# Weight sums on VectorE in two plain gate/up passes, six passes in Strassen's form, both gate-times-up products on GpSimd, and a chain spread over six half groups

## The chip, the cores and the metric

The kernel runs on the 8 cores of one Trainium2 chip. Each core takes two of the 16 sequences (4096 rows of 1024) and runs the same program; no data passes between cores. The metric is the device time of the slowest core in microseconds (us). Engines: TensorE (PE, and PEld for its weight loads), VectorE (DVE), ScalarE (ACT), GpSimd (POOL), SyncE (SP), which only issues transfers, and 16 DMA engines.

## The reference

Two layers, each a "sandwich" of attention and a gated feed-forward block. Cut to what matters:

```
x = x + ln(causal_attention(ln(x), Wq, Wk, Wv))          # layer 0
x = x + ln(ffn(ln(x), w_gate0, w_up0, w_down0))
x = x + ln(window_attention(ln(x), ...))                 # layer 1: only the last 32 positions attend,
x = x + ln(ffn(ln(x), w_gate1, w_up1, w_down1))          # the others get ln of x alone (gamma, beta)

ffn(x): h = silu(x @ w_gate.T / 127) * (x @ w_up.T / 127);  return h @ w_down.T / 127
```

Width 1024, hidden width 3072, weights of the feed-forward blocks are int32 between -127 and 127.

## The kernel before

**Attention (layer 0).** 32 tiles of 128 rows, n = 0..31, one iteration each. PE: transposes of the probabilities of n-1, scores of n, a transpose of a new x tile, `weighted` (probabilities times values) of n-1, values of a later tile, and in every fourth iteration eight query products. VectorE takes row maxima, layer-norm statistics of new x tiles and of the attention output, and a reciprocal root by small instructions (`rsqrt`, three iterations, lines 719 to 731); ScalarE does the exponential, applies the layer norms and copies PSUM out. GpSimd adds the residual (line 1308, two buffers `Y`), then SyncE stores the tile to `xa`.

GpSimd has a second job in these iterations: it prepares the feed-forward weights of both layers for Strassen's form. For each of 48 chunks (128 rows of the hidden width, one layer after the other) it loads the weights with a cast from int32 to bf16 (line 1249), makes four sums and differences (lines 1257 to 1263), and SyncE stores 640 KB to DRAM (`s_gu`, line 1428). `chunks(n)` puts one or two chunks into each iteration up to n = 27. The sums have two output buffers, so a chunk waits for the store of the chunk two before it. 24 raw casts from DRAM to DRAM (line 1267) and five of the layer-1 attention weights (line 1300) lie on the same queue. GpSimd also makes the input sums of pass 0.

**Feed-forward.** Eight passes B = 0..7 of 1024 rows; passes 0 to 3 are layer 0, 4 to 7 are layer 1; `BLOCK` gives the rows of a pass. A pass is `gate_up` and then `down`. `gate_up` goes through 24 groups g, each with 128 hidden units for 1024 rows, as seven products m1 to m7 of 4 matmuls of 512 columns (28 matmuls instead of 32). For one group: ScalarE copies m5 into the buffer `TA_` (line 1129), VectorE adds m2 (`sig`, line 878), then m1 (`tau`, line 886), m7 into `TD_` (line 829) and m6 (line 832); ScalarE copies m3 (line 1135), applies silu to m4 (line 1137) and to `TD_` (line 1096). Two gate-times-up products of 512 columns end the group: `h1` on VectorE (line 836) and `h0` on GpSimd (line 1320). PE waits at m5 for both outputs of two groups before, at m3 for the copy of m5, at m4 for `sig`, at m7 for silu of m4 of the group before, at m6 for the copy of m3. The copy of m5 of group g waits for `h1` of group g-2, the copy of m3 for `h0` of g-2. `down` is 8 row tiles of 48 matmuls, layer norm, residual add on GpSimd (line 1364) and store; meanwhile the inputs of the next pass are loaded, normalised and transposed, and GpSimd makes their Strassen sums.

**Chain.** For the 32 tiles of layer 1 that need no attention, a chain of layer norms runs beside `gate_up` of passes 1, 2, 3, 5 and 6, as steps k; a step treats tile k and ends tile k-1. It starts at half group 11k/2 on VectorE (statistics of both, one root) and one half group later on ScalarE (two applications, lines 1111 and 1116) and GpSimd (times gamma, plus beta, plus residual: lines 1336, 1338 and 1342, in one half group). A pass has 48 half groups.

**Tail.** Window attention for 64 rows, cut into 64 slots, lies inside `gate_up` of pass 4 (`tail_pieces`): each engine runs the slots due after each half group. SyncE loads its weights ahead of that pass's other loads (`tail_inputs`, lines 1536 to 1560).

Each engine runs its own program in the order of the code; waits are on semaphores.

## Time and profile before

| | us |
|---|---|
| median of 3 runs (lowest 3157.41, highest 3407.22) | 3157.65 |
| the profiled execution's own time | 3133.62 |
| span of its slowest core (core 7; the other cores 3107.8 to 3131.0) | 3132.1 |
| PE / VectorE / ScalarE / GpSimd busy in the span | 2581.3 / 1802.3 / 900.9 / 1237.6 |

The profiled execution is shown for core 7. Busy time is that of records; a matmul's record is longer than its share of the array, so a stretch is read by its length and its count, and not by PE's share alone. The granted clock is a mean of the two levels of TensorE, 1.2 and 2.4 GHz, as a share of the upper one.

### The profile page before, as it was taken

Reading aid. Unit: us, or ns where it says so; the run is one execution under the profiler, and the core shown is the slowest. Engines: PE = TensorE matmul, PEld = TensorE weight load, DVE = VectorE, ACT = ScalarE, POOL = GpSimd, SP = SyncE. Lnnn points to the kernel's source line nnn. Section 1 sums busy time; section 2 is a strip of 40 time slices with the busy share of each in tenths; the row PEclk is TensorE's granted clock in tenths of the full one; section 3 lists DMA queues with packets and bytes.
Section 4 is the critical chain, followed back from the end, with each engine's and each line's share of the span. In section 5 each row is a group of like instructions: output and inputs, shape, how many; then the busy total and the mean of one; then the engine's idle time right before and its main releaser. Section 6 shows DMA issues by size and latency. Waiting matters only on the chain.

```text
span 3132.1 us, 42011 instructions; the slowest of 8 cores (3107.8 to 3132.1 us)
## 1 busy us (share of the span) xinstructions
PE 2581.3 (82%) x12512; PEld 1172.2 (37%) x12512; DVE 1802.3 (58%) x3884; ACT 900.9 (29%) x1326; POOL 1237.6 (40%) x844
## 2 busy tenths in 40 slices
PE   6867966861589998898899889677789899899998
PEld 2333432420234433343343334233343344344443
DVE  3256554540435767677767767354467667657554
ACT  2322222320223323323332332234422332332320
POOL 0445556554232345355434534032234425315122
PEclk9979988986889999999999999789999999999999
...
GB/s 169 104 174 152 172 177 195 184 160 176 152 186 188 121 165 161 177 124 165 178 115 168 164 168 120 197 146 76 55 177 148 153 167 149 142 175 116 147 128 81
DMA packets 120989, 475.51 MB, mean 152 GB/s; under 512 B 11488, under 2 KB 13536, under 8 KB 120768
## 3 DMA queue, kind: packets, MB, share of 16 engines
...
q14 instruction: 115, 0.94, 0.1%
...
## 4 chain that ended last, share of the span: by engine, by line
PE 37%; DVE 18%; POOL 13%; DMA 13%; issue 12%; ACT 4%; SPq 1%; DVEq 1%; ACTq 0%; POOLq 0%; another core or an unknown queue 0%
PE PS L466 22%; PE PS L526 11%; DMA s_gu<-A 8%; DVE BNS L707 3%; DVE BNS L704 3%; POOL A L1259 3%; POOL A L1308 2%; DMA A<-xa 2%; DMA A<-s_gu 1%; POOL A L1257 1%; DVE NT L727 1%; DVE NT L729 1%; POOL A L1263 1%; POOL A L1261 1%; POOL A L1336 1%
## 5 line engine op out<-in xcount | busy, mean ns | idle before, releaser
L466 PE MATMUL PS<-A 128*128 128x512 bf16 x5376 | 1255.6, 395 | 173.7 <-ACT A L1129 54.0
L466 PEld LDWEIGHTS PS<-A 128*128 128x128 bf16 x5376 | 533.8, 101 | 877.5 <-issue 319.3
L526 PE MATMUL PS<-A 128*128 128x512 bf16 x3072 | 671.9, 380 | 0.0
L1320 POOL TENSOR_TENSOR A<-A 128x512 bf16<-128x512 f32 x192 | 251.4, 1310 | 818.6 <-ACT A L1096 818.6
L526 PEld LDWEIGHTS PS<-A 128*128 128x128 bf16 x3072 | 299.9, 98 | 357.2 <-issue 2.6
L878 DVE SCALAR_TENSOR_TENSOR A<-PS,A 128x512 f32<-128x512 f32 x192 | 132.6, 691 | 423.1 <-PE PS L466 271.9
L1364 POOL TENSOR_TENSOR A<-A 128x1024 f32<-128x1024 f32 x64 | 150.5, 2351 | 424.4 <-DVE A L916 424.4
L1135 ACT ACTIVATE A<-PS 128x512 f32<-128x512 f32 x192 | 114.2, 595 | 574.3 <-PE PS L466 472.4
L1035 ACT ACTIVATE A<-PS 128x512 bf16<-128x512 f32 (+5 forms) x246 | 175.0, 726 | 349.2 <-PE PS L352 169.7
L836 DVE TENSOR_TENSOR A<-A 128x512 bf16<-128x512 f32 x192 | 214.5, 1117 | 34.6 <-DVE A L832 34.6
L342 PE MATMUL PS<-IDN,A 128*128 128x128 bf16 x768 | 64.4, 237 | 204.8 <-ACT A L1031 203.5
L1129 ACT ACTIVATE A<-PS 128x512 f32<-128x512 f32 x192 | 113.6, 592 | 273.2 <-PE PS L466 262.1
L704 DVE BATCH_NORM_STATS2 BNS<-A 128x6 f32<-128x512 f32 x160 | 109.3, 683 | 136.3 <-DMA A<-xa 94.1
L1031 ACT ACTIVATE A<-A,NB,RS 128x1024 bf16<-128x1024 f32 x96 | 114.9, 1231 | 251.7 <-DVE NB L741 251.7
L364 PE MATMUL PS<-A 128*128 128x512 bf16 x512 | 126.1, 409 | 57.7 <-ACT A L1035 57.7
L829 DVE SCALAR_TENSOR_TENSOR A<-PS,A 128x512 f32<-128x512 f32 x192 | 131.8, 686 | 46.0 <-POOL A L1320 35.4
L1257 POOL TENSOR_TENSOR A<-A 128x512 bf16<-128x512 bf16 x48 | 55.4, 1155 | 253.9 <-DMA s_gu<-A 248.1
L409 PE MATMUL PS<-A 128*128 128x512 bf16 x544 | 144.2, 426 | 0.3 <-issue 0.3
L832 DVE SCALAR_TENSOR_TENSOR A<-PS,A 128x512 f32<-128x512 f32 x192 | 131.9, 687 | 8.6 <-PE PS L466 4.9
L886 DVE SCALAR_TENSOR_TENSOR A<-PS,A 128x512 f32<-128x512 f32 x192 | 131.1, 683 | 9.1 <-PE PS L466 8.0
L342 PEld LDWEIGHTS PS<-IDN,A 128*128 128x128 bf16 x768 | 52.3, 106 | 221.8 <-issue 217.3
L1137 ACT ACTIVATE A<-PS 128x512 f32<-128x512 f32 x192 | 114.3, 595 | 71.6 <-PE PS L466 71.5
...
## 6 DMA issues: line engine op xcount, KB each, us to landing
...
s_gu<-A SPq DMA_DIRECT2D x48, 640.0 KB, 11.0
...
```

The source lines that it names most:

```text
L409: ins = pe.matmul(bank(4 + dh), A[:, PT0(n) + kc * 128:PT0(n) + (kc + 1) * 128], A[:, V0(first + kc) + dh * 512: V0(first + kc) + (dh + 1) ...
L466: ins = pe.matmul(b, A[:, w + cc * 128:w + (cc + 1) * 128], A[:, x + cc * 512:x + (cc + 1) * 512], start=(fresh and cc == 0), stop=(cc == ...
L526: ins = pe.matmul(b, A[:, H0 + hc * 1024 + j * 128: H0 + hc * 1024 + (j + 1) * 128], A[:, WD0 + hc * 1024 + dh * 512: WD0 + hc * 1024 + (d ...
L704: step(dv.bn_stats(BNS[:, 12 * i:12 * i + 6], a))
L829: dv.scalar_tensor_tensor(out=TD_(g), in0=bank(group_bank(g, "m7")), scalar=DQ, in1=TA_(g), op0=ALU.mult, op1=ALU.add).then_inc(S["c_out"], 1)
L832: dv.scalar_tensor_tensor(out=TA_(g), in0=bank(group_bank(g, "m6")), scalar=DQ, in1=TA_(g), op0=ALU.mult, op1=ALU.add).then_inc(S["c_out"], 1)
L836: dv.tensor_tensor(out=A[:, H0 + g * 1024 + 512:H0 + (g + 1) * 1024], in0=TA_(g), in1=TC_(g), op=ALU.mult).then_inc(S["h1"], 1)
L878: dv.scalar_tensor_tensor(out=TA_(g), in0=bank(group_bank(g, "m2")), scalar=DQ, in1=TA_(g), op0=ALU.mult, op1=ALU.add).then_inc(S["sig"], 1)
L886: dv.scalar_tensor_tensor(out=TA_(g), in0=bank(group_bank(g, "m1")), scalar=DQ, in1=TA_(g), op0=ALU.mult, op1=ALU.subtract).then_inc(S["ta ...
L1035: ac.activation(out=dst, in_=src, func=AF.Copy, **kw).then_inc(free_sem(key), 1)
L1320: po.tensor_tensor(out=A[:, H0 + g * 1024:H0 + g * 1024 + 512], in0=TB_(g), in1=TD_(g), op=ALU.mult).then_inc(S["h0"], 1)
L1364: po.tensor_tensor(out=RX(idx), in0=W(idx), in1=RX(idx), op=ALU.add).then_inc(S["radd"], 1)
```

## The change

- The weight sums leave GpSimd and the attention. In the attention GpSimd now casts all raw weights from DRAM to DRAM into `s_gu` (two transfers for each of 24 pieces, half of them the new columns 3584 to 4607), the layer-1 attention weights in between, and adds the residual.
- Passes 0 and 4 (one for each layer) compute gate and up plainly: 48 half groups of 16 matmuls, silu on ScalarE, gate times up on VectorE straight from PSUM. They read the raw weights (two loads of 256 KB for a chunk, four buffers), VectorE makes the four weight sums of each chunk from the same buffers, and SyncE stores them to `s_gu` for the other passes. No input sums are made for these passes; their inputs' successor loads wait for the last store.
- The other six passes keep Strassen's form. `h1` moves from VectorE to GpSimd, ahead of `h0` of the same group.
- The chain: 6, 6, 7, 7 and 6 tiles instead of 8, 7, 8, 6 and 3; one step for every six half groups. VectorE's part is cut in three (statistics of the new tile, of the old tile, then the root), ScalarE applies in the fourth half group, GpSimd multiplies by gamma in the fourth, adds beta in the fifth and the residual in the sixth.
- `normal` uses a root with two iterations in place of three (`scaled_rsqrt`; constants folded into the variances).
- The order of row blocks in layer 0 becomes 0, 2, 1, 3.

The diff, cut to its core:

```diff
-BLOCK = (0, 1, 2, 3, 0, 2, 1, 3)
+ROOT_MAGIC = 1595932665.0
+ROOT_A = 0.12839875321259048
+ROOT_1 = 1.19462228
+ROOT_2 = 0.7567368123864517
+
+
+BLOCK = (0, 2, 1, 3, 0, 2, 1, 3)
+PLAIN = {0: 0, 4: 1}
+FACTORED = {1: 0, 2: 1, 3: 2, 5: 3, 6: 4, 7: 5}
...
-CHAIN = {1: [0, 1, 2, 3, 4, 5, 6, 7], 2: [8, 9, 10, 11, 12, 13, 14], 3: [16, 17, 18, 19, 20, 21, 22, 23],
-         5: [15, 24, 25, 26, 27, 28], 6: [29, 30, 31]}
+CHAIN = {1: [0, 1, 2, 3, 4, 5], 2: [6, 7, 16, 17, 18, 19], 3: [20, 21, 22, 23, 8, 9, 10],
+         5: [11, 12, 13, 14, 15, 24, 25], 6: [26, 27, 28, 29, 30, 31]}
...
+        def GR0(c):
+            return kb((145, 149, 137, 141)[c % 4])
 
         def WOUT0(c):
-            return kb(196 + 5 * (c % 2))
+            return kb(153) if c % 2 == 0 else kb(124)
+
+        def SG(i):
+            return f32(158, 512) if i % 2 == 0 else f32(204, 512)
...
+            def gate_up_plain(B):
+                for q in range(8):
+                    wait_free(pe, ("X", xf_unit(B, q)))
+                for i in range(48):
+                    n, hc, half = 48 * PLAIN[B] + i, i // 2, i % 2
+                    c = 24 * PLAIN[B] + hc
+                    if i >= 3:
+                        pe.wait_ge(S["pair_free"], n - 2)
+                    elif B:
+                        pe.wait_ge(S["down_free"], 8 * B - 2 + i)
+                    elif i == 2:
+                        pe.wait_ge(S["o_apply"], 32)
+                    if half == 0:
+                        pe.wait_ge(S["gr_in%d" % (c % 4)], 32 * (c // 4 + 1))
+                    for sel, sem, low, high in ((0, "gate", 512, 1536), (1, "up", 1024, 0)):
+                        for cc in range(8):
+                            w = GR0(c) + (low + cc * 128 if cc < 4 else high + (cc - 4) * 128)
+                            ins = pe.matmul(bank(2 * (i % 3) + sel), A[:, w:w + 128],
+                                            A[:, XQ0(half) + cc * 512:XQ0(half) + (cc + 1) * 512],
+                                            start=(cc == 0), stop=(cc == 7))
+                        ins.then_inc(S[sem], 1)
...
+            def scaled_rsqrt(v, h, y, t, dst):
+
+                settle()
+                step(dv.tensor_scalar(out=y.bitcast(I32), in0=v.bitcast(I32), scalar1=-0.5, scalar2=ROOT_MAGIC,
+                                      op0=ALU.mult, op1=ALU.add))
+                step(dv.tensor_scalar(out=h, in0=v, scalar1=-0.5, scalar2=None, op0=ALU.mult))
+                settle()
+                for it, c in enumerate((ROOT_1, ROOT_2)):
+                    if v.shape[1] == 1:
+                        step(dv.scalar_tensor_tensor(out=t, in0=y, scalar=h, in1=y, op0=ALU.mult, op1=ALU.mult))
+                    else:
+                        step(dv.tensor_tensor(out=t, in0=y, in1=y, op=ALU.mult))
+                        settle()
+                        step(dv.tensor_tensor(out=t, in0=t, in1=h, op=ALU.mult))
+                    settle()
+                    step(dv.scalar_tensor_tensor(out=dst if it else y, in0=t, scalar=c, in1=y, op0=ALU.add, op1=ALU.mult))
+                    settle()
+
...
+            def chunk_sums(B, hc):
+                c = 24 * PLAIN[B] + hc
+                w, o = GR0(c), WOUT0(c)
+                if hc == 0 and B:
+                    dv.wait_ge(S["xst"], xf_unit(B, 7) + 1)
+                dv.wait_ge(S["gr_in%d" % (c % 4)], 32 * (c // 4 + 1))
+                if c >= 2:
+                    dv.wait_ge(S["wout%d" % (c % 2)], 16 * (c // 2))
+                dv.tensor_tensor(out=A[:, o:o + 512], in0=A[:, w + 512:w + 1024], in1=A[:, w:w + 512], op=ALU.add
+                                 ).then_inc(S["wsum"], 1)
+                dv.tensor_tensor(out=A[:, o + 512:o + 1536], in0=A[:, w + 1024:w + 2048], in1=A[:, w:w + 1024],
+                                 op=ALU.subtract).then_inc(S["wsum"], 1)
+                dv.tensor_tensor(out=A[:, o + 1536:o + 2048], in0=A[:, w + 512:w + 1024], in1=A[:, w + 1024:w + 1536],
+                                 op=ALU.add).then_inc(S["wsum"], 1)
+                dv.tensor_tensor(out=A[:, o + 2048:o + 2560], in0=A[:, w + 1536:w + 2048], in1=A[:, w:w + 512],
+                                 op=ALU.add).then_inc(S["wsum"], 1)
+
+            def gate_up_plain(B):
+                for i in range(48):
+                    n, hc, half = 48 * PLAIN[B] + i, i // 2, i % 2
+                    dv.wait_ge(S["silu"], n + 1)
+                    dv.wait_ge(S["up"], n + 1)
+                    dv.scalar_tensor_tensor(out=A[:, H0 + hc * 1024 + half * 512: H0 + hc * 1024 + (half + 1) * 512],
+                                            in0=bank(2 * (i % 3) + 1), scalar=DQ, in1=SG(i), op0=ALU.mult, op1=ALU.mult
+                                            ).then_inc(S["pair_free"], 1)
+                    if half == 0:
+                        chunk_sums(B, hc)
+                    tail_pieces(B, i)
+
...
                 dv.scalar_tensor_tensor(out=TA_(g), in0=bank(group_bank(g, "m6")), scalar=DQ, in1=TA_(g), op0=ALU.mult,
                                         op1=ALU.add).then_inc(S["c_out"], 1)
-                dv.wait_ge(S["c_out"], 2 * (ch + 1))
-                dv.wait_ge(S["s21"], ch + 1)
-                dv.tensor_tensor(out=A[:, H0 + g * 1024 + 512:H0 + (g + 1) * 1024], in0=TA_(g), in1=TC_(g), op=ALU.mult
-                                 ).then_inc(S["h1"], 1)
...
             def chain_step(B, i):
                 chain = CHAIN.get(B, [])
-                for k in range(len(chain) + 1):
-                    if not chain or i != chain_at(k):
-                        continue
+                k, part = divmod(i, 6)
+                if not chain or k > len(chain) or part > 2:
+                    return
+                if part == 0 and k < len(chain):
+                    c = C_OF[chain[k]]
+                    settle()
+                    dv.wait_ge(S["cx_in%d" % (k % 3)], 16 * C_NTH[c])
+                    bn(0, CX(c)[:, 0:512], CX(c)[:, 512:1024])
+                if part == 1 and k:
+                    d = C_OF[chain[k - 1]]
+                    settle()
+                    dv.wait_ge(S["c_bet"], d + 1)
+                    bn(1, CW(d)[:, 0:512], CW(d)[:, 512:1024])
+                if part == 2:
                     keys = []
                     settle()
                     if k < len(chain):
-                        c = C_OF[chain[k]]
...
+            def gate_up_plain(B):
+                for i in range(48):
+                    n = 48 * PLAIN[B] + i
+                    ac.wait_ge(S["gate"], n + 1)
+                    if i >= 2:
+                        ac.wait_ge(S["pair_free"], n - 1)
+                    ac.activation(out=SG(i), in_=bank(2 * (i % 3)), func=AF.Silu, scale=DQ).then_inc(S["silu"], 1)
+                    tail_pieces(B, i)
+
...
             def cast_raw(l, i):
-                po.dma_start(out=s_gu[l][i * 256:(i + 1) * 256, 0:1024], in_=gu[l][i * 256:(i + 1) * 256, 0:1024]
-                             ).then_inc(S["wraw%d" % l], 16)
+                for to in (0, 3584):
+                    of = to and 1024
+                    po.dma_start(out=s_gu[l][i * 256:(i + 1) * 256, to:to + 1024],
+                                 in_=gu[l][i * 256:(i + 1) * 256, of:of + 1024]).then_inc(S["wraw%d" % l], 16)
...
-                    for c in chunks(n):
-                        chunk_sums(c)
-                        if c + 2 < 48:
-                            chunk_load(c + 2)
-                    if n < 24:
-                        cast_raw(n // 12, n % 12)
-                    if 24 <= n < 29:
-                        po.dma_start(out=s_l1w[n - 24][:, :], in_=l1w[n - 24][:, :], max_dma_last_dim=4096
+                    if n < 12:
+                        cast_raw(0, n)
+                    elif n < 17:
+                        po.dma_start(out=s_l1w[n - 12][:, :], in_=l1w[n - 12][:, :], max_dma_last_dim=4096
                                      ).then_inc(S["cast_w"], 16)
-                    if n >= 29:
-                        input_sums(0, n - 29)
-                    if n == 31:
-                        input_sums(0, 3)
...
             def hidden(B, g):
-                ch = 24 * B + g
+                ch = fgroup(B, g)
+                po.wait_ge(S["c_out"], 2 * (ch + 1))
+                po.wait_ge(S["s21"], ch + 1)
+                po.tensor_tensor(out=A[:, H0 + g * 1024 + 512:H0 + (g + 1) * 1024], in0=TA_(g), in1=TC_(g), op=ALU.mult
+                                 ).then_inc(S["h1"], 1)
                 po.wait_ge(S["k12"], ch + 1)
                 po.wait_ge(S["s11"], ch + 1)
                 po.tensor_tensor(out=A[:, H0 + g * 1024:H0 + g * 1024 + 512], in0=TB_(g), in1=TD_(g), op=ALU.mult
...
             def chain_step(B, i):
                 chain = CHAIN.get(B, [])
-                for k in range(len(chain) + 1):
-                    if not chain or i != chain_at(k) + 1:
-                        continue
-                    if k < len(chain):
-                        t = chain[k]
-                        c = C_OF[t]
+                k, part = divmod(i, 6)
+                if not chain or k > len(chain):
+                    return
+                if k < len(chain) and part in (3, 4):
+                    t = chain[k]
+                    c = C_OF[t]
+                    if part == 3:
                         po.wait_ge(S["c_w"], c + 1)
                         if t in (15, 31):
                             po.wait_ge(S["cw_in"], 16 if t == 15 else 32)
                         if k == 0:
                             po.wait_ge(S["gb_in"], 64 if B > TAIL_PASS else 32)
                         po.tensor_tensor(out=CW(c), in0=CW(c), in1=GAM, op=ALU.mult).then_inc(S["c_gam"], 1)
+                    else:
                         po.wait_ge(S["c_gam"], c + 1)
                         po.tensor_tensor(out=CW(c), in0=CW(c), in1=BET, op=ALU.add).then_inc(S["c_bet"], 1)
-                    if k:
-                        d = C_OF[chain[k - 1]]
-                        po.wait_ge(S["c_z"], d + 1)
-                        po.tensor_tensor(out=CX(d), in0=CW(d), in1=CX(d), op=ALU.add).then_inc(S["c_add"], 1)
...
+            def gate_up_plain(B):
                 if B == TAIL_PASS:
                     tail_inputs()
                 for hc in range(24):
-                    ch = 24 * B + hc
-                    chain_moves(B, hc)
+                    c = 24 * PLAIN[B] + hc
                     if hc == 20 and B != TAIL_PASS:
                         for jj in range(4):
                             rx_load(B, jj)
-                    if 1 <= hc < 22:
-                        sp.wait_ge(S["m6"], ch)
-                        gu_chunk(ch + 2)
-                if B in CHAIN and len(CHAIN[B]) == 8:
-                    chain_store(B, 7)
+                    chunk_store(c)
+                    sp.wait_ge(S["up"], 2 * (c + 1))
+                    if hc + 4 < 24:
+                        raw_chunk(c + 4)
                 if B == TAIL_PASS:
```

What stands where now, on the engines that wait or are waited for. First GpSimd in the attention. Before, one iteration with one chunk (the sums, the load of the chunk after next, a raw cast, the residual add) and the start of the next one:

```order
L1257 TENSOR_TENSOR A<-A 128x512
L1259 TENSOR_TENSOR A<-A 128x1024
L1261 TENSOR_TENSOR A<-A 128x512
L1263 TENSOR_TENSOR A<-A 128x512
L1249 DMA A<-gu 128x2048
L1267 DMA s_gu<-gu 256x1024
L1308 TENSOR_TENSOR A<-A 128x1024
L1257 TENSOR_TENSOR A<-A 128x512
L1259 TENSOR_TENSOR A<-A 128x1024
```

After, at the same place, two raw casts and the residual add (line 1384 is line 1308 of before), repeated in 24 of the 32 iterations:

```order
L1353 DMA s_gu<-gu 256x1024 x2
L1384 TENSOR_TENSOR A<-A 128x1024
L1353 DMA s_gu<-gu 256x1024 x2
L1384 TENSOR_TENSOR A<-A 128x1024
L1353 DMA s_gu<-gu 256x1024 x2
```

The sums and their waits have gone from between two residual adds.

GpSimd in `gate_up` of pass 1. Before, a chain step is gamma, beta and residual in a row (lines 1336, 1338, 1342), and then `h0` of two or three groups (line 1320):

```order
L1336 TENSOR_TENSOR A<-A 128x1024
L1338 TENSOR_TENSOR A<-A 128x1024
L1342 TENSOR_TENSOR A<-A 128x1024
L1320 TENSOR_TENSOR A<-A 128x512 x3
L1336 TENSOR_TENSOR A<-A 128x1024
```

After, `h1` (line 1396) and `h0` (line 1400) of each group, with gamma (1417), beta (1420) and residual (1424) between them:

```order
L1417 TENSOR_TENSOR A<-A 128x1024
L1420 TENSOR_TENSOR A<-A 128x1024
L1396 TENSOR_TENSOR A<-A 128x512
L1400 TENSOR_TENSOR A<-A 128x512
L1424 TENSOR_TENSOR A<-A 128x1024
L1396 TENSOR_TENSOR A<-A 128x512
L1400 TENSOR_TENSOR A<-A 128x512
L1396 TENSOR_TENSOR A<-A 128x512
L1400 TENSOR_TENSOR A<-A 128x512
L1417 TENSOR_TENSOR A<-A 128x1024
```

The residual add now comes behind the `h1` and `h0` of a group; gamma and beta still follow each other.

VectorE in `gate_up` of pass 0. Before, one group (m7, m6, `h1`, `tau`, `sig`):

```order
L829 SCALAR_TENSOR_TENSOR A<-PS,A 128x512
L832 SCALAR_TENSOR_TENSOR A<-PS,A 128x512
L836 TENSOR_TENSOR A<-A 128x512
L886 SCALAR_TENSOR_TENSOR A<-PS,A 128x512
L878 SCALAR_TENSOR_TENSOR A<-PS,A 128x512
```

After, one chunk (line 910 is gate times up of one half, lines 896 to 902 the weight sums):

```order
L910 SCALAR_TENSOR_TENSOR A<-PS,A 128x512
L896 TENSOR_TENSOR A<-A 128x512
L898 TENSOR_TENSOR A<-A 128x1024
L900 TENSOR_TENSOR A<-A 128x512
L902 TENSOR_TENSOR A<-A 128x512
L910 SCALAR_TENSOR_TENSOR A<-PS,A 128x512 x2
```

The four sums stand between the two halves of a chunk, ahead of nothing but the second half's product.

## Rows read from the trace of the kernel before

**Rows 1.** Windows: stretch, length, busy us (count) by engine, clock, DMA share, GB/s.

```profile
113.00:871.10 758.10, 502.54 (x2567) 240.82 (x2566) 356.76 (x758) 172.46 (x231) 391.35 (x311) 0.83 0.76 169
871.10:1034.80 163.70, 149.03 (x666) 65.75 (x665) 82.00 (x131) 54.08 (x95) 35.47 (x29) 0.96 0.66 185
1123.40:1312.70 189.30, 158.60 (x665) 66.73 (x664) 136.29 (x294) 69.64 (x109) 90.65 (x47) 0.93 0.44 152
1402.20:1583.40 181.20, 152.75 (x666) 65.47 (x665) 130.56 (x276) 67.26 (x107) 83.39 (x44) 0.96 0.45 157
1673.30:1862.30 189.00, 157.56 (x666) 66.30 (x665) 136.51 (x294) 69.79 (x109) 90.70 (x47) 0.94 0.43 153
1951.90:2268.00 316.10, 223.76 (x1321) 100.15 (x1319) 146.65 (x243) 124.51 (x194) 65.52 (x44) 0.88 0.41 118
2368.80:2545.70 176.90, 155.14 (x665) 66.28 (x664) 125.63 (x256) 65.18 (x105) 75.92 (x41) 0.94 0.46 155
2634.50:2797.70 163.20, 148.34 (x665) 65.14 (x664) 101.99 (x196) 57.90 (x99) 52.76 (x32) 0.97 0.42 149
2886.90:3034.90 148.00, 145.09 (x665) 65.28 (x664) 82.53 (x130) 51.31 (x93) 30.32 (x23) 0.99 0.45 149
```

**Rows 2.** Waits in 150:871: us in total, times, longest.

```profile
POOL A L1257 <- DMA s_gu<-A: 248.1, 25, 14.7
...
DVE BNS L704 <- DMA A<-xa: 81.0, 4, 67.3
```

**Rows 3.** Timeline, attention, VectorE and ScalarE: start, us, instruction, [idle before <- releaser].

```profile
546.37 2.89 DVE L727 TENSOR_TENSOR NT<-NY 128x2 f32<-128x2 f32 x1
...
551.79 1.21 ACT L1077 ACTIVATE A<-PS,NB,RS 128x1024 f32<-128x1024 f32 x1 [4.53 <-DVE NB L741]
...
563.12 0.16 DVE L727 TENSOR_TENSOR NT<-NY 128x2 f32<-128x2 f32 x1
...
563.92 0.16 DVE L727 TENSOR_TENSOR NT<-NY 128x2 f32<-128x2 f32 x1
...
565.02 1.20 ACT L1077 ACTIVATE A<-PS,NB,RS 128x1024 f32<-128x1024 f32 x1 [1.09 <-DVE NB L741]
```

**Rows 4.** Timeline, PE: products of pass 7; one transposed tile in the attention.

```profile
2893.40 141.71 PE L466 MATMUL PS<-A 128*128 128x512 bf16 x648 [2.91 <-DVE A L878]
...
153.90 0.61 PE L342 MATMUL PS<-IDN,A 128*128 128x128 bf16 x8
```

**Rows 5.** Timeline, one chain step in pass 3.

```profile
1723.28 1.24 ACT L1111 ACTIVATE A<-A,NB,RS 128x1024 f32<-128x1024 f32 x1 [4.01 <-DVE NB L741]
...
1723.98 1.02 PE L466 MATMUL PS<-A 128*128 128x512 bf16 x4 [1.23 <-DVE A L878]
...
1724.67 2.36 POOL L1336 TENSOR_TENSOR A<-A 128x1024 f32<-128x1024 f32 x1 [4.47 <-ACT A L1111]
...
1733.87 0.60 ACT L1135 ACTIVATE A<-PS 128x512 f32<-128x512 f32 x1 [5.60 <-POOL A L1320]
...
1735.10 5.12 PE L466 MATMUL PS<-A 128*128 128x512 bf16 x23 [1.99 <-ACT A L1137]
```

**Rows 6.** Timeline, a group of pass 7, which has no chain.

```profile
2963.70 0.59 ACT L1129 ACTIVATE A<-PS 128x512 f32<-128x512 f32 x1
...
2967.01 0.69 DVE L836 TENSOR_TENSOR A<-A 128x512 bf16<-128x512 f32 x1 [0.17 <-DVE A L832]
...
2969.99 1.27 POOL L1320 TENSOR_TENSOR A<-A 128x512 bf16<-128x512 f32 x1 [4.77 <-ACT A L1096]
```

**Rows 7.** Timeline, pass 4 with the tail.

```profile
2000.63 6.39 PE L466 MATMUL PS<-A 128*128 128x512 bf16 x16 [20.16 <-DMA A<-s_gu]
...
2152.61 0.63 PE L634 MATMUL PS<-IDN,A 128*128 128x128 bf16 x8 [4.80 <-DVE A L977]
2152.64 2.36 DVE L1011 TENSOR_TENSOR A<-A 128x1024 bf16<-128x1024 bf16 x2 [0.17 <-DVE A L977]
```

**Rows 8.** The page, DMA issues: count, KB each, median us to landing.

```profile
s_gu<-A SPq DMA_DIRECT2D x48, 640.0 KB, 11.0
```

316 lines of the change are left out of this document (168 added, 148 removed).

## The prediction

> **What bounds the kernel now.** I read the windows by stage first. The cuts are the first row maximum of the attention (113), the first product of pass 0 (871), and for each pass the first product of `gate_up` and the first matmul of `down`. In [rows 1] the reader is to see two things. From 113 to 871 PE is busy 503 of 758 us at a granted clock of 0.83, so it waits and part of its work runs at the lower level, 1.2 GHz. And `gate_up` with the same matmuls takes 148.0 us in pass 7, which has no chain, and 189.3, 181.2, 189.0, 176.9 and 163.2 us in the five passes with one, roughly in proportion to their 8, 7, 8, 6 and 3 tiles.
>
> Then the waits of the attention: GpSimd's first weight sum waits 248 us for the store of sums two chunks back [rows 2]; such a store takes 11.0 us to land, with two buffers [rows 8]. GpSimd also has to add the residual of every tile, and only two `Y` buffers lie between it and ScalarE, so the whole iteration runs at the pace of sums and stores. Its operations also hold VectorE up: an instruction on two elements took 2.89 us beside them [rows 3].
>
> Last the chain steps [rows 5]: PE waits 1.23 us for `sig`, which stood behind the statistics on VectorE, and 1.99 us for silu of m4, because ScalarE's copy of m3 had waited 5.60 us for an `h0` that stood behind gamma, beta and residual on GpSimd. With five passes of 148.0, the chain costs 899.6 - 740.0 = 159.6 us for 32 tiles, 5.0 each.
>
> **The attention.** The change removes the sums, their loads and stores and pass 0's input sums from it, and adds 24 raw casts; GpSimd issues two transfers an iteration where it issued two or three. Nothing waits for a cast until late: the first at iteration 29, and SyncE at the loads of pass 4 for the second layer's. What is left is PE's own work and its chain with VectorE and ScalarE. From 113 on PE still has 1920 matmuls of 512 columns (448 in queries, 384 in values, 544 each in scores and weighted sums, counted from the loops) and 528 transposes. By [rows 4] that is 1920 x 141.71/648 = 1920 x 0.2187 = 420 us and 528 x 0.61/8 = 40 us: a floor of 113 + 460 = 573. Iterations with few keys do not fill that floor: output statistics, root, application, normalisation of the next tile, its transpose and the weighted sum follow each other. One such iteration, the seventh of the second sequence, took 565.02 - 551.79 = 13.2 us [rows 3], where its own 44 matmuls and 14 transposes are 10.7. One iteration of the root takes 563.92 - 563.12 = 0.80 us [rows 3] and one is left out, so 12.4; with 0.44 us less for every key tile less in the weighted sum, the first eight iterations of a sequence are 9.8 to 12.9 us against 5.1 to 11.7 of PE's work: 24 us over the floor for each sequence, 47 for both. The first loads of pass 0's rows cost 81 us of waiting now [rows 2], nearly all in one wait behind late iterations; I leave 8 of it, and 10 for clock losses and the query products. 573 + 47 + 8 + 10 = 638 against 871: **-233**. Bounds: without the 18 and half of the 47, 596; with every iteration under eight keys at the 16 us that one gets with an operation in its way (13.2 + 2.89), 113 + 460 + 2 x 8 x (16.1 - 8.4) = 696, and 10 more, 706 (8.4 is the mean of PE's work there).
>
> **Pass 0** has 768 matmuls instead of 672: 768 x 0.2187 = 168, and 1 for the start, against 163.7, of which 672 x 0.2187 = 147 were products and the rest waits, most of them for the first weights: **+5**. ScalarE needs one activation of about 0.59 us and VectorE one product of about 0.69 for each half group of 3.5 us [rows 6]. The sums are 24 x (three of 512, one of 1024 columns). The trace has no such bf16 operation on VectorE; the nearest rows are 0.69 for 512 columns of f32 [rows 6] and 2.36/2 = 1.18 for 1024 of bf16 with repeated operands [rows 7]: 3.3 us for a chunk of 7.0, hidden behind PE, since a half group's banks are needed again three half groups later. The lower end is half of it; without that cover it would be 24 x 3.3 = 79 us a pass. The wait that I add is for the store of two chunks before: 11.0 us [rows 8] against 14.0 less 3.3. It fits barely, and the buffers give 7 us more. The loads of the next pass's rows now follow the last store, about 8 us into `down`, of which most was spare: **+4** for passes 0 and 4 together.
>
> **Pass 4.** 96 more matmuls are +21. The wait of 20.16 us for weights behind `tail_inputs` [rows 7] shrinks by about 7, as four chunks are loaded ahead. Of the waits inside the tail, the one of 4.80 for VectorE's probabilities [rows 7] stays or grows (sums stand ahead of it now), while the waits for copies and `sig` of Strassen's form go. I put these at -19: **-5** in all, between -35 (all such waits gone) and +40 (sums and GpSimd's tail products in turn).
>
> **The six passes.** `h1` goes from 0.69 on VectorE to about 1.27 on GpSimd [rows 6]. Without a chain GpSimd then works 2.5 of 6.1 us a group, and the copy of m5 that waits for `h1` two groups back has time. With it: six products and three chain operations of 2.36 [rows 5] in three groups, 14.7 of 18.4 us. Gamma, beta, residual now leave `h0` in time, so the wait of 1.99 goes. What is late next is ScalarE: both applications (1.24 each) stand ahead of the next group's copy of m5, and they wait for the root. Between the end of m5 and m3 PE has four products, 3.5 us, of which copy and hand-over take 0.8. Two applications take 2.5 of the 2.7 left; the root comes 0.7 to 1.8 us after ScalarE is free, as it stands between two GpSimd products. That makes 0.5 to 1.6 us, and about 0.8 more at the next m5, whose banks come free later: I take 1.9 for each of 27 full steps, 0.6 for the 10 steps at the ends, and 6 for the two tiles that take tail rows: 63. 159.6 - 63 = **-97**, between -145 (0.4 us for each of 37 steps) and -30 (3.5 us each).
>
> The order of row blocks only changes which rows a pass takes: 0. The shorter root also takes about 0.5 us off each passage to the next pass and off the end: **-4**.
>
> **Sum.** -233 + 5 + 4 - 5 - 97 - 4 = -330. From the profiled execution's 3133.6 that is 2804; the median of the runs shown lies 24 above that execution, and I add it: **2828**.
>
> **Rivals.**
> - The attention stays on a chain of VectorE and ScalarE at about 16 us for short iterations, or DMA is what held it: against it, the share of 0.76 [rows 1] contains 48 loads and 48 stores that go. It would end at 706: 2828 + 68 = 2896. Chance 0.15.
> - The longer `h1` lies on the path of every group: 144 x (1.27 - 0.69) = 84 us [rows 6], 2828 + 84 = 2912. Against it: in pass 7 the copy of m5 follows `h1` of two groups before by more than a group less 1.27. Chance 0.08. The Trainium skill, "GPSIMD Engine Reference", section "Engine selection", speaks for this rival and against the change: it puts two-input elementwise work on VectorE, GpSimd being about twice as slow. The ratio of the two rows, 1.8, agrees.
> - The chain costs as much per step as before, because GpSimd's products block the root. For it: 2.89 us for an instruction on two elements beside GpSimd's work [rows 3], where 0.16 is usual. 2828 + 97 = 2925. Chance 0.10. The Trainium skill, "SBUF — State Buffer", section "SBUF: two separate sides", describes the port that both engines share as a lock held for a whole instruction; the 2.89 fits that.
> - The change doesn't take the sums out of the way, but moves the wait: stores land too late in the plain passes. At 16 us a store instead of 11 each pair of chunks takes 19.3 instead of 14.0 and each plain pass 64 more: 2956. Against: SyncE has little else to issue there. Chance 0.03.
> - Slower than before: GpSimd becomes the limit of all 144 groups. The gain of 330 is gone when a group takes 2.3 us more, 8.4; 2% slower needs 2.7 more. Then each product would take over twice its 1.27. At 9 us a group: 2828 + 144 x 2.9 = 3246. Chance 0.02.
> - Better: the attention at 596 and a chain that costs nothing, 2828 - 42 - 53 = 2733. Chance 0.12.
>
> **How the numbers follow.** My forecast has 0.50; its own range, from the bounds of attention and chain half used, is 2780 to 2880. The range of 0.8 reaches to the better case and the first three rivals: 2740 to 2925. Faster by over 2%, about what a measurement of this kernel tells from no change, is below 3094: all cases but the last slower one and strays, 0.96; within 2%, 0.02; slower 0.02.
>
> **What would show it.** First product of pass 0 near 638; its `gate_up` near 169; the passes with a chain 154 to 164 us, pass 7 at 148; pass 4 near 311. Wrong it is if GpSimd is busy almost throughout a pass, if VectorE waits for `s_gu` stores, or if iterations with few keys stay at 16 us.

## The result, and the profile after

The changed kernel runs at 0.905 of the time before, 95% interval 0.900 to 0.909: 2850.4 and 2858.9 us against 3150.1 to 3157.7. The forecast was 2828, with a range from 2740 to 2925. Four other runs of it, the profiled one among them, had one die at a lower granted clock (0.94 against 0.97 in that one) and took 2919 to 3069 us; they are left out, as is one of 3407 before. The rows here are of core 1, on the other die, span 2855.3 us.

Windows by stage of the kernel after, with the columns of [rows 1]: the attention, `gate_up` of pass 0, of passes 1 to 3, of pass 4 with the tail, and of passes 5 to 7:

```profile
113.00:651.50 538.50, 469.14 (x2580) 231.37 (x2579) 230.78 (x668) 174.03 (x232) 100.76 (x82) 0.95 0.90 155
651.50:844.50 193.00, 171.38 (x769) 75.95 (x768) 73.55 (x155) 31.08 (x50) 5.66 (x5) 0.96 0.70 190
931.00:1087.90 156.90, 146.69 (x665) 64.53 (x664) 99.48 (x212) 66.24 (x105) 100.82 (x64) 0.99 0.51 174
...
1420.90:1578.20 157.30, 145.34 (x665) 63.90 (x664) 104.89 (x229) 68.94 (x107) 105.08 (x66) 1.00 0.51 177
1666.40:2020.30 353.90, 246.37 (x1426) 112.34 (x1425) 155.58 (x266) 100.81 (x147) 38.47 (x21) 0.86 0.43 125
...
2363.70:2524.10 160.40, 147.12 (x666) 64.46 (x665) 98.79 (x212) 66.57 (x105) 100.82 (x64) 0.99 0.51 171
2612.20:2757.70 145.50, 143.53 (x666) 64.93 (x665) 68.38 (x105) 51.52 (x93) 59.49 (x46) 1.00 0.43 151
```

Against [rows 1] the attention is 219.6 us shorter (758.1 to 538.5) and the six passes 111.7 (1047.6 to 935.9). Pass 0 is 29.3 longer and pass 4 37.8. The rest, `down` and the ends, is 12.6 shorter. That makes 276.8, the difference of the two spans. Part of each gain is clock: PE's busy time for the same products of the six passes fell from 917.5 to 875.1 us, as the granted clock of those with a chain rose from between 0.93 and 0.97 to 0.99 and 1.00.

Waits of the attention after, with the columns of [rows 2]: GpSimd's residual addition, and VectorE's statistics of pass 0's rows:

```profile
POOL A L1384 <- ACT A L1171: 535.5, 31, 120.1
...
DVE BNS L752 <- DMA A<-xa: 31.9, 6, 16.7
```

GpSimd, which stood 248.1 us for stores of sums [rows 2], now waits for work. VectorE still waits for loads of pass 0's rows (`xa`). DMA issues of the same core, as in [rows 8]:

```profile
s_gu<-A SPq DMA_DIRECT2D x48, 640.0 KB, 3.5
s_gu<-gu POOLq DMA_DIRECT2D x48, 512.0 KB, 53.3
```

A store of sums lands in 3.5 us where it took 11.0, but a cast of raw columns needs 53.3: GpSimd issues them faster than they land, and the DMA engines are 0.90 busy in the attention.

Timeline of pass 0's start (start, us, instruction, [idle before <- releaser]):

```profile
659.34 3.36 POOL L1388 DMA_DIRECT2D A<-dt  x4
659.60 0.42 DVE L896 TENSOR_TENSOR A<-A 128x512 bf16<-128x512 bf16 x1
659.88 2.39 SPq L1512 DMA_DIRECT2D A<-s_gu  x4
659.93 0.69 DVE L898 TENSOR_TENSOR A<-A 128x1024 bf16<-128x1024 bf16 x1
...
674.66 15.35 PE L517 MATMUL PS<-A 128*128 128x512 bf16 x64 [9.18 <-DMA A<-s_gu]
```

Waits of the whole of `gate_up` of pass 0:

```profile
DVE A L896 <- DMA s_gu<-A: 38.9, 6, 9.1
...
PE PS L517 <- DMA A<-s_gu: 21.5, 4, 9.2
```

GpSimd issues all four loads of down weights just before SyncE issues the loads of raw chunks 2 and 3. PE then waits 9.18 us for a raw chunk, 21.5 in all, and VectorE 38.9 in all for stores of sums.

A chain step in pass 3, the place of [rows 5]: the root on VectorE (L786 to L798), `h0` on GpSimd, the two applications and the copy of m5 on ScalarE, and m3 on PE:

```profile
1470.74 0.88 DVE L786 TENSOR_SCALAR NY<-VR 128x2 int32<-128x2 int32 x1
...
1473.03 1.27 POOL L1400 TENSOR_TENSOR A<-A 128x512 bf16<-128x512 f32 x1 [1.43 <-ACT A L1199]
1473.13 1.18 DVE L798 SCALAR_TENSOR_TENSOR RS<-NT,NY 128x2 f32<-128x2 f32 x1
...
1474.73 1.24 ACT L1214 ACTIVATE A<-A,NB,RS 128x1024 f32<-128x1024 f32 x1 [1.84 <-DVE NB L807]
1475.88 1.23 ACT L1219 ACTIVATE A<-A,NB,RS 128x1024 f32<-128x1024 f32 x1
1477.02 0.57 ACT L1232 ACTIVATE A<-PS 128x512 f32<-128x512 f32 x1
...
1477.73 2.58 PE L482 MATMUL PS<-A 128*128 128x512 bf16 x10 [1.74 <-ACT A L1232]
```

The two applications stand ahead of the copy of m5 and PE waits 1.74 us for it, 9.4 us in 6 steps of the pass. Two of the root's instructions on two elements took 0.88 and 1.18 us; the second ended just when `h0`, begun before it, had ended.

Pass 4, at its start and at the first whole step of the tail:

```profile
1677.58 15.30 SPq L1641 DMA_DIRECT2D A<-s_l1w  x4
...
1708.56 0.89 SPq L1523 DMA_DIRECT2D s_gu<-A  x1
...
1717.26 0.42 DVE L896 TENSOR_TENSOR A<-A 128x512 bf16<-128x512 bf16 x1 [32.64 <-DMA s_gu<-A]
...
1725.72 0.58 PE L605 MATMUL PS<-IDN,A 64*128 64x64 bf16 x8 [38.44 <-ACT A L1268]
...
1776.97 4.37 POOL L1484 TENSOR_TENSOR A<-A 128x1024 bf16<-128x1024 bf16 x2 [0.47 <-PE PS L661]
1777.19 2.39 DVE L898 TENSOR_TENSOR A<-A 128x1024 bf16<-128x1024 bf16 x1
...
1781.88 1.21 DVE L1057 TENSOR_REDUCE NM<-PS 128x1 f32<-128x1024 f32 x1
...
1786.23 1.01 PE L671 MATMUL PS<-IDN,A 128*128 128x128 bf16 x8 [5.93 <-ACT A L1314]
```

Both waits of PE in the tail's steps, for ScalarE's exponential and for VectorE's probabilities, first before the change and then after it:

```profile
PE PS L634 <- DVE A L977: 36.9, 8, 4.8
...
PE PS L626 <- ACT A L1212: 14.1, 8, 1.9
```

```profile
PE PS L671 <- ACT A L1314: 38.8, 8, 5.9
...
PE PS L679 <- DVE A L1068: 24.3, 8, 3.0
```

SyncE spends 30 us on issuing the tail's weights before it issues the first store of sums. The third chunk's sums wait 32.64 us for that store, the tail's first statistics stand behind them, and PE idles 38.44. In each step of the tail the sums stand ahead of the row maximum, beside GpSimd's products; the sum of 1024 columns takes 2.39 us there and 0.69 alone. PE then waits 5.93 for the exponential, which needs the row maximum. This wait grew from 14.1 to 38.8 us, while the one for the probabilities shrank from 36.9 to 24.3.

### The profile page after: what moved, and what is told of

It is laid out like the page before. It is cut to its first block, busy times and chain, and to the rows that moved or that the text cites. A ratio compares the mean times of both kernels' runs of the same rounds, so it can differ in the third digit from the quotient of the medians.

```text
span 2917.6 us, 40656 instructions; the slowest of 8 cores (2833.5 to 2917.6 us)
## 1 busy us (share of the span) xinstructions
PE 2609.7 (89%) x12704; PEld 1190.6 (41%) x12704; DVE 1452.0 (50%) x3409; ACT 862.2 (30%) x1230; POOL 1016.9 (35%) x684
## 4 chain that ended last, share of the span: by engine, by line
PE 69%; DVE 11%; issue 6%; DMA 6%; ACT 4%; SPq 2%; POOL 1%; DVEq 1%; another core or an unknown queue 0%; ACTq 0%; POOLq 0%
PE PS L564 22%; PE PS L482 22%; PE PS L517 9%; PE PS L425 3%; PE PS L380 3%; PE PS L368 3%; PE PS L401 3%; DMA A<-xa 2%; PE PS L358 1%; DMA s_gu<-A 1%; ACT A L1219 1%; DVE NB L807 1%; DVE BNS L755 1%; PE PS L446 1%; DVE NY L786 1%
## 5 line engine op out<-in xcount | busy, mean ns | idle before, releaser
L482 PE MATMUL PS<-A 128*128 128x512 bf16 x4032 | 919.2, 390 | 58.3 <-ACT A L1232 43.7
L564 PE MATMUL PS<-A 128*128 128x512 bf16 x3072 | 704.5, 393 | 0.0
L482 PEld LDWEIGHTS PS<-A 128*128 128x128 bf16 x4032 | 398.2, 100 | 577.4 <-issue 205.8
L564 PEld LDWEIGHTS PS<-A 128*128 128x128 bf16 x3072 | 307.4, 100 | 382.5 <-issue 110.6
L1449 POOL TENSOR_TENSOR A<-A 128x1024 f32<-128x1024 f32 x64 | 150.5, 2351 | 715.3 <-DVE A L1007 715.3
L517 PE MATMUL PS<-A 128*128 128x512 bf16 x1536 | 366.3, 400 | 20.1 <-DMA A<-s_gu 20.1
L1384 POOL TENSOR_TENSOR A<-A 128x1024 f32<-128x1024 f32 x32 | 75.1, 2348 | 549.5 <-ACT A L1171 549.5
L970 DVE SCALAR_TENSOR_TENSOR A<-PS,A 128x512 f32<-128x512 f32 x144 | 99.4, 690 | 303.7 <-ACT A L1232 190.7
L1396 POOL TENSOR_TENSOR A<-A 128x512 bf16<-128x512 f32 x144 | 182.5, 1268 | 183.3 <-DVE A L926 183.3
L517 PEld LDWEIGHTS PS<-A 128*128 128x128 bf16 x1536 | 154.3, 102 | 217.2 <-issue 61.7
L1400 POOL TENSOR_TENSOR A<-A 128x512 bf16<-128x512 f32 x144 | 182.7, 1269 | 142.3 <-ACT A L1199 142.3
L1237 ACT ACTIVATE A<-PS 128x512 f32<-128x512 f32 x144 | 86.0, 597 | 418.0 <-PE PS L482 418.0
L910 DVE SCALAR_TENSOR_TENSOR A<-PS,A 128x512 bf16<-128x512 f32 x96 | 66.0, 690 | 222.2 <-PE PS L517 179.0
L1232 ACT ACTIVATE A<-PS 128x512 f32<-128x512 f32 x144 | 85.1, 591 | 248.6 <-PE PS L482 194.1
L755 DVE BATCH_NORM_STATS2 BNS<-PS 128x6 f32<-128x512 f32 x96 | 66.0, 687 | 156.2 <-PE PS L564 156.2
L1193 ACT ACTIVATE A<-PS 128x512 f32<-128x512 f32 x96 | 57.2, 597 | 252.6 <-PE PS L517 245.3
L425 PE MATMUL PS<-A 128*128 128x512 bf16 x544 | 130.9, 397 | 0.4 <-issue 0.3
L401 PE MATMUL PS<-A 128*128 128x512 bf16 (+3 forms) x640 | 128.1, 354 | 2.6 <-ACT A L1129 2.6
```

Of the source, the lines that this page charges most:

```text
L401: ins = pe.matmul(PS[:, o:o + w_], q, A[:, XT0(4 * j) + cc * 512: XT0(4 * j) + cc * 512 + w_], start=(cc == 0), stop=(cc == 7))
L425: ins = pe.matmul(bank(4 + dh), A[:, PT0(n) + kc * 128:PT0(n) + (kc + 1) * 128], A[:, V0(first + kc) + dh * 512: V0(first + kc) + (dh + 1) ...
L482: ins = pe.matmul(b, A[:, w + cc * 128:w + (cc + 1) * 128], A[:, x + cc * 512:x + (cc + 1) * 512], start=(fresh and cc == 0), stop=(cc == ...
L517: ins = pe.matmul(bank(2 * (i % 3) + sel), A[:, w:w + 128], A[:, XQ0(half) + cc * 512:XQ0(half) + (cc + 1) * 512], start=(cc == 0), stop=( ...
L564: ins = pe.matmul(b, A[:, H0 + hc * 1024 + j * 128: H0 + hc * 1024 + (j + 1) * 128], A[:, WD0 + hc * 1024 + dh * 512: WD0 + hc * 1024 + (d ...
L970: dv.scalar_tensor_tensor(out=TA_(g), in0=bank(group_bank(g, "m2")), scalar=DQ, in1=TA_(g), op0=ALU.mult, op1=ALU.add).then_inc(S["sig"], 1)
```

## The experiments

Stage times below are those of one core of a run, unless more are named.

**The down weights of pass 0, later.**

```diff
-            down_weights(0)
+                if B == 0:
+                    for q in range(4):
+                        po.wait_ge(S["up"], 16 + 6 * q)
+                        down_weights(0, q)
```

> Pass 0 of the changed kernel takes 193.0 us from the first product to the first matmul of the down product where 169 was forecast, and PE waits 21.5 us of it for the loads of raw weights, while GpSimd's four loads of down weights run. Here those four loads are issued one by one in the middle of pass 0 (after 8, 11, 14 and 17 chunks) and nothing else changes. Theory: the down weights crowd the DMA engines just when chunks 2 and 3 and the first stores are wanted; then the stage falls to about 172 us and VectorE's wait for the store of sums (9.13 us) goes as well. Rival: two store buffers and four load buffers are too few for a chunk of 7 us in any case; then it stays at 188 or more. Other stages unchanged in both, unless the last quarter of the weights lands late, which would show as a wait at the start of the down product.

Window of pass 0 on core 5, and VectorE's wait for stores in it:

```profile
661.70:827.50 165.80, 165.80 (x770) 75.19 (x769) 73.98 (x155) 31.04 (x50) 5.71 (x5) 1.00 0.83 222
```

```profile
DVE A L896 <- DMA s_gu<-A: 7.7, 4, 5.1
```

PE never stands still, on any of the eight cores. Two store buffers and four load buffers suffice; the transfers issued at the same time were the cause of the waits. The time followed on two cores only: 165.8 and 166.3 us, at a granted clock of 1.00. The other six took 183.0 to 191.1 at 0.86 to 0.90, hardly less than the 187 to 193 of the change. Without its waits PE ran there at a lower clock. The Trainium skill, "DMA: Bandwidth & Descriptors", section "Issuing engines are not separate DMA queues", says that transfers of GpSimd and SyncE interleave on the same 16 engines; this run agrees.

**In pass 4, the store of sums ahead of the weights.**

```diff
-                for w in range(4):
-                    (load of tail weight w)
+                l1w_load(0)
...
+                    if B == TAIL_PASS and hc < 3:
+                        l1w_load(hc + 1)
+                    if B == TAIL_PASS and hc == 6:
+                        first_wo()
```

> In pass 4 of the changed kernel PE stands idle 38.4 us near the start; VectorE waits 32.6 us there for the store of the first chunk's sums, which SyncE issues behind the four big loads of the tail's weights. Here only the first of these loads stays ahead; the other three follow one by one behind the first three chunks, the fifth behind the seventh. Theory: the order on SyncE makes the wait, so it shrinks to under 8 us and pass 4 goes from 353.9 to about 320 us. Rival: the tail's own steps (8 of about 29 us each, and the projections before them) carry the stage, and the later weights hold the tail up as long as the store did; then it stays above 340.

The wait at the start of pass 4:

```profile
PE PS L605 <- ACT A L1268: 10.6, 1, 10.6
```

38.4 became 10.6, and the pass took 329.2 us instead of 353.9, where 320 had been expected. The order on SyncE made most of the wait.

**In pass 4, the sums in odd half groups.**

```diff
-                    if half == 0:
+                    if half == (B == TAIL_PASS):
                         chunk_sums(B, hc)
```

> In pass 4 the sums of a chunk stand on VectorE ahead of the tail's row maximum and of its probabilities, both in even half groups; PE idles 5.18 and 3.03 us in each of the 8 steps of the tail, which take 29.0 us each against 24.7 before the change. Here the sums of pass 4 are made in the odd half groups, whose places on VectorE the tail leaves empty. Theory: it is the place on VectorE that costs; each step falls to about 25 us and pass 4 from 353.9 to about 322. Rival: the sums cost by holding GpSimd's tail products up (1.12 us goes to 2.4 beside them and the products to 4.4), wherever they stand; then the steps stay above 28 us and pass 4 above 344.

PE's waits in the steps of the tail, and the window of pass 4:

```profile
PE PS L679 <- DVE A L1068: 11.6, 8, 1.6
...
PE PS L671 <- ACT A L1314: 7.7, 8, 1.0
```

```profile
1647.60:1936.90 289.30, 221.83 (x1403) 105.09 (x1426) 127.71 (x267) 100.36 (x147) 35.71 (x21) 0.92 0.54 153
```

The pass fell to 289.3, twice the gain that I expected. The two waits went from 63.1 to 19.3 us, down by 43.8; the rest, some 20, is clock: PE's busy time for the same work went from 246.4 to 221.8 as the granted clock rose from 0.86 to 0.92.

**All three.**

> The three edits together: down weights in the middle of pass 0, stores of sums ahead of the tail's weights on SyncE, sums of pass 4 in odd half groups. If they are separate causes the gains add: pass 0 at about 172 and pass 4 at about 290 us, so about 85 us less than the changed kernel in all, 0.97 of its time and about 0.88 of the kernel before. If one of the causes of pass 4 only hides another (the tail's weights then come too late, or ScalarE and the two banks of the tail bound it), pass 4 stays above 315 and the whole gains under 60 us.

The time was 2810 us beside 3158 for the kernel before. Pass 0 took 165.8 to 167.6 us on four cores and 190.4 to 191.3, at a clock of 0.86, on the others. Pass 4 took 278.9 us, 75 less than in the changed kernel, where the two edits of pass 4 singly gave 24.7 + 64.6 = 89. One new wait, in the timeline of pass 4:

```profile
1706.75 0.49 SPq L1651 DMA_DIRECT2D A<-s_l1w  x1
...
1748.95 0.42 DVE L896 TENSOR_TENSOR A<-A 128x512 bf16<-128x512 bf16 x1 [14.22 <-DMA s_gu<-A]
...
1752.32 1.01 PE L679 MATMUL PS<-IDN,A 128*128 128x128 bf16 x8 [15.51 <-DVE A L1068]
```

The fifth load of tail weights, issued behind the seventh chunk, does to a later store what the first four did to the first.

**The six passes: which edit made the gain.** Four runs. The first puts `h1` back on VectorE, behind the finish of m6:

```diff
+                dv.tensor_tensor(out=A[:, H0 + g * 1024 + 512:H0 + (g + 1) * 1024], in0=TA_(g), in1=TC_(g), op=ALU.mult
+                                 ).then_inc(S["h1"], 1)
...
-                po.tensor_tensor(out=A[:, H0 + g * 1024 + 512:H0 + (g + 1) * 1024], in0=TA_(g), in1=TC_(g), op=ALU.mult
-                                 ).then_inc(S["h1"], 1)
```

The second puts a step's statistics and root into one half group, and its three operations on GpSimd into the next. The third does both. The fourth undoes GpSimd's half alone. The two halves of the spread, VectorE's (second and third run) and GpSimd's (second to fourth):

```diff
-                if not chain or k > len(chain) or part > 2:
+                if not chain or k > len(chain) or part != 2:
```


```diff
-                if k < len(chain) and part in (3, 4):
+                if part != 3:
+                    return
+                if k < len(chain):
                     (gamma, then beta)
-                if k and part == 5:
+                if k:
                     (residual)
```

> The six Strassen passes of the changed kernel take 929 to 936 us together up to the down product (1047.6 before), pass 7 without a chain 145.5. Here h1 goes back to VectorE, behind the finish of m6, and the chain stays spread over its half groups. Theory: the spread made the gain and h1 on GpSimd only moves 0.69 us a group off VectorE; then the six passes rise by 5 to 30 us, pass 7 to about 147. Rival: h1 on GpSimd made the gain; then they go to 1010 us or more.

> Only the spread is undone: all statistics and the root of a step stand in one half group on VectorE, and gamma, beta and residual together in the next on GpSimd, ahead of h0; h1 stays on GpSimd and the tiles of each pass stay. Theory: the spread made the gain, and with h1 on GpSimd as well its queue is 1.27 us longer each group; then the six passes come to 1030 to 1080 us, and PE waits about 2 us for silu of m4 in each step as before the change. Rival: h1 off VectorE made the gain; then they stay under 965.

> Both are undone: h1 on VectorE, statistics and GpSimd's chain operations together as before the change, with only the step's period (six half groups for five and a half) and the shorter root left. Theory: the six passes come to about 1040 us, near the 1047.6 before, and the two edits taken singly and together tell whether they add. Rival: the period or the root made much of the gain; then the passes stay under 1000 us.

> Of the spread only GpSimd's half is undone: gamma, beta and residual of a step stand together in one half group ahead of h0, while VectorE's statistics and root stay in three half groups and h1 stays on GpSimd. Undoing both halves cost 107 us over six passes (929 to 936 became 1043). Theory: it is the copy of m3 behind h0 behind the chain's three operations that made PE wait, so GpSimd's half is most of it, and the six passes come to 990 us or more. Rival: the root behind statistics on VectorE, on which sig and tau wait, is most of it; then they stay under 970.

The six passes together, over all eight cores: 934 to 944 us with `h1` on VectorE, 1040 to 1054 without the spread, 1025 to 1032 with neither, 981 to 986 with only GpSimd's half undone (929 to 936 on cores 0 to 3 of the changed kernel, 1035 to 1048 before). Pass 7 took 145.4 us on at least one core of each. By the means, the spread made 88 of 110 us, the period with the shorter root 14, and moving `h1` 8. Without the spread, moving `h1` cost 17.

Waits in pass 3, first with the whole spread undone (six steps, up to 1600 us), then with GpSimd's half undone:

```profile
ACT A L1213 <- DVE NB L807: 19.7, 6, 3.5
...
PE PS L482 <- ACT A L1231: 17.9, 6, 3.4
```

```profile
ACT A L1232 <- POOL A L1396: 24.6, 13, 3.8
...
PE PS L482 <- ACT A L1232: 16.0, 11, 2.0
```

The fourth run came between both expectations: undoing GpSimd's half costs 50 us, undoing VectorE's half as well 62 more, so each is worth about half. VectorE's half was not undone by itself. My theory for it named the wrong wait, too. It is not the copy of m3 behind `h0`; the copy of m5 waits for `h1`, which stands behind the chain's three operations. With statistics and root in one half group as well, the root comes late too, and each of 6 steps costs PE about 3 us. Undoing the whole spread also lowers the granted clock of the passes with a chain from 0.99 and 1.00 to between 0.93 and 0.95 on the core shown.

**The attention: sums alone, stores alone, fewer casts.** Two runs put one part of the old work back into the changed kernel; the third takes casts out.

```diff
+                    for c in chunks(n):
+                        extra_sums(c)
```

```diff
+                    for c in chunks(n):
+                        sp.dma_start(out=scr[c * 128:(c + 1) * 128, :], in_=A[:, WV0:WV0 + 2560]).then_inc(S["scr"], 16)
```

```diff
-                    elif n < 29:
-                        cast_raw(1, n - 17)
...
+                    if B < 4 and g % 6 == 3:
+                        cast_raw(1, 4 * (B - 1) + g // 6)
```

> The changed kernel with the sums alone put back into the attention: GpSimd makes the four sums of 48 chunks (1.15, 2.12, 1.15 and 1.15 us each, 267 us in all) at the iterations where it made them before, on fixed data, with no load for them, no store and no wait; nobody uses the results. The first product of pass 0 stands at 640 to 652 us in the changed kernel and at 871 before. Theory, that of the prediction: the stores of sums that GpSimd waited for set the pace, so without them the sums fit into GpSimd's free time and only lengthen what they collide with on VectorE; then the first product stands at 650 to 700. Rival: GpSimd's own time in the order of an iteration (two chunks and the residual are 13.5 us of some 16) held the attention; then it stands at 760 or later.

> The changed kernel with 48 stores of 640 KB put into the attention, issued by SyncE at the iterations where the sums' stores stood before, from data that lie there (the weights of the values), to memory that nobody reads; nobody waits for them inside the attention, and no sum is made there. Theory: it was GpSimd's wait for such stores that cost, not the transfers; then the first product of pass 0 comes no later than 690 us. Rival: the DMA engines, 0.90 busy in the attention of the changed kernel at 158 GB/s, are what bounds it; 31 MB more are 200 us at that rate, and the first product stands at 780 or later.

> In the changed kernel the 24 transfers that cast the raw columns of the second layer leave the attention and go into the passes 1 to 3, four pairs to a pass, issued by GpSimd every sixth group. Theory: the casts fill the DMA engines of the attention (0.90 busy; a load of x_in lands in 20 us, a cast in 53), which makes the waits for xa (31.9 us of VectorE) and some of PE's; then the first product of pass 0 comes 15 to 30 us earlier than 640 to 652, and passes 1 to 3 rise by under 5 us each. Rival: PE and its chain with VectorE and ScalarE bound the attention, as forecast; then it comes less than 8 us earlier, and the casts only cost in the passes.

Window of the attention with the sums, on core 0:

```profile
113.00:685.30 572.30, 485.75 (x2568) 234.77 (x2567) 281.67 (x668) 172.77 (x231) 357.21 (x270) 0.93 0.77 146
```

With the stores, the window and one of its waits, on core 0:

```profile
113.00:718.50 605.50, 475.22 (x2558) 232.12 (x2557) 230.88 (x667) 172.41 (x229) 100.72 (x82) 0.90 0.92 190
```

```profile
DVE BNS L760 <- DMA A<-xa: 68.8, 4, 57.6
```

Without the second layer's casts, the same wait on core 3:

```profile
DVE BNS L752 <- DMA A<-xa: 9.5, 2, 4.9
```

The first product of pass 0 came at 681 to 700 us with the sums, over eight cores, and at 719 to 748 with the stores, where four cores of the changed kernel have 640.5 to 651.5. By the medians (694, 736 and 648) the sums cost some 46 us, by what they collide with: VectorE's busy time rose from 231 to 282 us for the same instructions. Part of that is clock, 0.85 to 0.93 against 0.95 and 0.96. The stores fit neither theory. They did not bound the stage by bytes, since the engines moved 190 GB/s beside them; but they cost some 88, though nobody waits for them. In that run the longest wait for the rows of pass 0, at the end, is 31 to 58 us, where the changed kernel has 9 to 17 and the kernel before has 67.3 [rows 2]. Together that is some 134 of the 220 between before and after, if the two add. The rest must lie in what was not put back (GpSimd's wait for the stores, the 48 loads of the sums, the input sums of pass 0, the root's third iteration) or in sums and stores acting together. That was not tried.

The fewer casts settle little. With them the first product came at 625 to 632 us on one die and at 647 to 651 on the other, there at a clock of 0.91 to 0.93. But the stage varies by as much without a change to it: the best version below has the attention of the changed kernel, and its eight cores have 629 to 639 us, at a clock of 0.95 and 0.96. The wait for `xa` is shorter on all cores, 9.5 to 12.6 us against 16.6 to 23.0 in the best version. The six passes took 936 to 952 us, and that kernel took 2883 us in its one run: no gain is shown.

**The best version.** The three edits, the fifth load in six parts behind six chunks, and in the first 14 half groups of pass 4 the tail ahead of the sums.

```diff
-                    if B == TAIL_PASS and hc == 6:
-                        first_wo()
+                    if B == TAIL_PASS and 6 <= hc < 12:
+                        part_wo(hc - 6)
...
+                    if i < 14:
+                        tail_pieces(B, i)
                     if half == (B == TAIL_PASS):
                         chunk_sums(B, hc)
-                    tail_pieces(B, i)
+                    if i >= 14:
+                        tail_pieces(B, i)
```

> The three edits that each shortened its stage (down weights in the middle of pass 0; stores of sums ahead of the tail's weights on SyncE; sums of pass 4 in odd half groups) and two more for waits that were left in their combination: the fifth load of tail weights, behind which a store of sums came 14.2 us late and PE idled 15.5 us, is split into six parts issued behind six chunks; and in the first 14 half groups of pass 4 the tail's pieces stand ahead of the sums on VectorE (PE idled 10.9 us for them). Theory: the combination had pass 4 at 275 to 279 us; with both waits gone it comes to about 258, pass 0 stays at 166 to 168, and the whole is about 2.5% under the changed kernel's undisturbed time, 0.87 to 0.88 of the kernel before. Rival: the tail's weights and stores now share the queue longer and the waits only move to the projections; then pass 4 stays above 270 and the whole at 0.885 or more.

Windows of pass 0 on core 1, the slowest, and of pass 4 on core 5, the fastest:

```profile
638.80:829.50 190.70, 190.70 (x770) 80.99 (x769) 73.91 (x155) 31.08 (x50) 5.71 (x5) 0.86 0.69 193
```

```profile
1598.80:1859.00 260.20, 232.49 (x1471) 109.09 (x1470) 129.56 (x274) 99.60 (x146) 40.41 (x23) 0.99 0.59 169
```

Its time is 0.873 of the kernel before (0.868 to 0.879), against 0.905 (0.900 to 0.909) for the change: it beats both. Pass 4 takes 260 to 265 us on its eight cores, where the change has 346 to 354. Pass 0 takes 165.8 to 166.8 on four cores and 190.3 to 191.1 on the four others. Of the 100 us by which core 1 is faster than core 1 of the change, 90 are pass 4's and 2 are pass 0's.

## Why the prediction was right or wrong

The mean of the two times, 2854.6, lies 27 us above the forecast, inside the range. Part of that is luck. Between the two profiled cores the stages gave 276.8 us where the sum had 330, 53 less. The forecast added 24 us because the runs before lay that much above their profiled execution; those after lie at the span of the core read, 2855, so the 24 hid nearly half of the miss. The single terms were further off, and partly cancelled.

- **Attention, -233:** measured -219.6, the first product at 651.5 against 638 (640.5 on the best core of that die). The floor and the short iterations held: three row maxima among few-key iterations stand at 432.25, 443.61 and 455.04, 11.4 us apart, where 12.4 was worked out for the same place and the rival had 16. The step that failed is "nothing waits for a cast until late" as a reason to cost the casts at nothing: nobody waits for the cast, but the loads of rows land beside it. I left 8 us for `xa`; VectorE waited 31.9, and 9.5 to 12.6 with half the casts out. The cause that I named for the old time, GpSimd held at the pace of sums and stores, is shown in part only: sums and stores put back singly cost some 134 of 220, and the stores did so with nobody waiting for them.
- **Pass 0, +5:** measured +29.3. The products were right: with the transfers moved the stage took 165.8, less than the 169 forecast, on the cores that ran it at a clock of 1.00. The step that failed is the cover of the first loads and stores. I set 11.0 us a store against 14.0 less 3.3 with SyncE as the only issuer, and left out that GpSimd issues 6 MB of down weights there at the same moment. The sign that the prediction gave for being wrong, VectorE waiting for `s_gu` stores, showed with 38.9 us. That the clock can be lower in a pass in which PE never waits (0.86, 190 us) was not thought of either.
- **The sums, 3.3 us a chunk:** 0.42 three times and 0.69, 1.95 in all, near the lower bound.
- **Loads behind the last store, +4:** `down` became shorter, 86.5 for 88.6 in pass 0 and 96.0 for 100.8 in pass 4; nothing showed.
- **Pass 4, -5:** measured +37.8, almost at the upper bound of +40. PE's busy time rose by 22.6 us, 21 of them put. The step that failed is the waits, which I let fall by 26 and which rose by 15 (the stage less PE's busy time went from 92.3 to 107.5 us). The wait of 20.16 us [rows 7] went. In its place came one of 38.4, since the first store of sums stands behind `tail_inputs` on SyncE, and a wait of VectorE for it holds up the tail behind it. "Stays or grows" was said of the wait for the probabilities, which shrank; the one that grew, from 14.1 to 38.8, is that for the exponential, whose row maximum stands behind the sums. The bound of +40 named the right mechanism, sums and GpSimd's products in turn; the forecast should have stood nearer to it.
- **Six passes, -97:** measured -111.7, and the place was right: the applications ahead of the copy of m5 behind the root. Against pass 7 of the same kernel the five passes with a chain cost 62.9 us, where 63 were left. PE's waits for that copy are 45.6 of it, 1.57 a time where 1.9 were put; no wait of 0.8 at the next m5 shows. The 15 us beyond the forecast are the base: pass 7, without a chain, took 145.5 instead of 148.0, six times. (Most cores before had 146.4 there; what shortened it is open.)
- **Root, -4:** the `down` stages but those of passes 0 and 4 are 5.7 us shorter in sum: five by 0.6 to 1.7 each, while the last, with the end, is 0.4 longer.
- **The rivals:** `h1` on the path of every group is refuted by the first of the four runs on the chain. The root is blocked by GpSimd's products, as that rival said (1.18 us for two elements), but a step still costs about 2 us and not 5 (62.9 for 32 tiles). Late sum stores, given 3 in 100, did come, in both plain passes, and for a reason that I had not priced: not slow stores but other transfers issued ahead of them. Together with the tail's steps that was the largest miss, 67 us. In the better case, the 53 us for a chain that costs nothing should have been the 63 that the sum had left.
